# Factor rows of the interaction layer: read back from rows in memory, in place of parts, transposes and picks

### What is the reference?

```python
e = jnp.stack([tbl_f[ids[:, f]] for f in range(39)], axis=1)  # (1024, 39, 16), fp32
# layer 1: all products of two fields, summed with W0 (1521, 128), for each d of 16
z0 = einsum('bmd,bnd->bdmn', e, e).reshape(1024, 16, 39 * 39)
X1 = einsum('bdp,po->bod', z0, W0)
# layer 2: fields times layer-1 rows, summed with W1 (39 * 128, 128)
z1 = einsum('bmd,bnd->bdmn', e, X1).reshape(1024, 16, 39 * 128)
X2 = einsum('bdp,po->bod', z1, W1)
z = concatenate([X1, X2], axis=1).sum(-1)                      # (1024, 256)
h = relu(concatenate([z, dense_ctx], 1) @ W_top1 + b_top1)     # 272 -> 512
h = relu(h @ W_top2 + b_top2)                                  # 512 -> 256
y = h @ W_top3                                                 # 256 -> 1
```

### What was edited?

The steps, the 32 elements and layer 2 stay. 36 fields are gathered with 9 DMAs for each step, and 3 fields with 3 DMAs for each group of four steps (39 for 128 elements, 40 before). SP writes a step's embeddings to DRAM as rows of 512 values, one row for each field (three DMAs, one of them the first rows again behind the last), and, when these have landed, reads them back with ten DMAs: 120 rows of `first` (each field three times) and 120 rows of each of seven chunks of second factors, 120 x 8 x 2 KB = 1.97 MB. Parts, transposes on VectorE, picks, and the copy of `first` are gone; products are made in place in SBUF. Chunks are handled in pieces of 1, 2, 2 and 2, the first three pieces (five chunks) split high and low, the last as fp32. The warm-up matmuls, the order on each engine and the placing of the top layers change too.

```diff
...
-QUADS = 4
-SLOTS = 10
+MAIN, EXTRA = 36, 3
+SLOTS = MAIN * STEP // P
+GATHERS = EXTRA + GROUP * SLOTS
+EMBS = 6
...
-SPLIT = (0, 1, 3, 4)
-AHEAD = 3
-RING = 7
-EMBS = 3
+AGAIN_P = 96
+ROWS = NM + AGAIN_P * SLOTS // STEP
+SCRATCH = 4
+BANDS = 3
+CHUNKS = 7
+K = NM * BANDS
+PIECES = ((0,), (1, 2), (3, 4), (5, 6))
+SPLIT = 3
+NP = len(PIECES)
+ZS = 3
+SHARES = ((0, 32), (32, 40))
-L2_FIELDS = (5, 6, 2)
+L2_FIELDS = (4, 5, 4)
+TOP_BLOCKS = (3, 2, 1, 1)
...
-        first = sb("first", [P, 2, COLS])
-        products = sb("products", [P, RING, COLS])
-        high = sb("high", [P, len(SPLIT), COLS], F32R)
-        low = sb("low", [P, len(SPLIT), COLS], F32R)
-        small = sb("small", [P, 2, COLS], F32R)
+        extra = sb("extra", [P, 2, EXTRA, D])
+        first = sb("first", [P, ZS, COLS])
+        z = sb("z", [P, ZS, CHUNKS, COLS])
+        high = sb("high", [P, SPLIT_CHUNKS, COLS], F32R)
+        low = sb("low", [P, SPLIT_CHUNKS, COLS], F32R)
...
-        z_ps = [bank(f"z_ps{i}", COLS) for i in range(AHEAD)]
-        work_ps = bank("work_ps", COLS)
-        x1_ps = bank("x1_ps", COLS)
-        l2_ps = bank("l2_ps", COLS)
+        x1_ps = [bank(f"x1_ps{i}", COLS) for i in range(2)]
+        x_ps = bank("x_ps", BLOCKS * NM)
+        mlp_ps = [bank(f"mlp_ps{i}", 512) for i in range(2)]
...
+            def write(s):
+                at = s % SCRATCH
+                main = emb[:, s % EMBS, :, :].rearrange("p j d -> p (j d)")
+                sp.wait_ge(gathered[s % EMBS], 16 * SLOTS * (s // EMBS + 1))
+                sp.dma_start(x_d[at, 0:MAIN, :].rearrange("f (a e) -> (f a e)", e=D).rearrange("(p e) -> p e", p=P),
+                             main).then_inc(written, 16)
+                sp.dma_start(x_d[at, NM:ROWS, :].rearrange("f e -> (f e)").rearrange("(p e) -> p e", p=AGAIN_P),
+                             main[0:AGAIN_P, :]).then_inc(written, 16)
+                g = s // GROUP
+                sp.wait_ge(extra_gathered[g % 2], 16 * EXTRA * (g // 2 + 1))
+                p = s % GROUP * STEP
+                sp.dma_start(x_d[at, MAIN:NF, :].rearrange("k (b e) -> b k e", e=D),
+                             extra[p:p + STEP, g % 2, :, :]).then_inc(written, 16)
+            def load_rows(s, out, share, band, begin, count):
+                f0, f1 = share
+                base = x_d[s % SCRATCH, f0 + begin:f0 + begin + 1, :]
+                rows = bass.AP(base.tensor, base.offset,
+                               [[COLS, f1 - f0], [band * COLS, BANDS], [1, count * COLS]])
+                sp.dma_start(out[BANDS * f0:BANDS * f1, :], rows
+                             ).then_inc(loaded[s % ZS][0 if band == 0 else piece_of(begin)], 16)
+            def piece_of(c):
+                return next(i for i, p in enumerate(PIECES) if c in p)
+            def load(s):
+                sp.wait_ge(written, 16 * WRITES * (s + 1))
+                if s == 0:
+                    sp.wait_ge(zeros_written, 16 * SCRATCH)
+                if s >= ZS:
+                    sp.wait_ge(used, NP * (s - ZS + 1))
+                    sp.wait_ge(x_turned, s - ZS + 1)
+                for share in SHARES:
+                    load_rows(s, first[:, s % ZS, :], share, 0, 0, 1)
+                for piece, chunks in enumerate(PIECES):
+                    for share in SHARES:
+                        load_rows(s, z[:, s % ZS, chunks_of(piece), :].rearrange("p c e -> p (c e)"), share, CHUNKS,
+                                  chunks[0], len(chunks))
...
+            for s in range(STEPS):
+                if s >= SCRATCH:
+                    for piece in range(NP):
+                        old = s - SCRATCH
+                        sp.wait_ge(loaded[old % ZS][piece], 16 * loads_of(piece) * (old // ZS + 1))
+                write(s)
+                load(s)
+                if s < W1_LOADS:
+                    m = slice(s * W1_FIELDS, min((s + 1) * W1_FIELDS, NF))
+                    sp.dma_start(w1_sb[:, m, :], w1.rearrange("(m n) o -> n m o", n=NO)[:, m, :]
+                                 ).then_inc(w1_loaded, 16)
...
+            for g in range(GROUPS):
+                pool.wait_ge(ids_ready, min(g + 1, 2))
+                if g >= 2:
+                    pool.wait_ge(written, 16 * WRITES * GROUP * (g - 1))
+                for k in range(EXTRA):
                     pool.indirect_dma_start(
+                for s in range(GROUP * g, GROUP * (g + 1)):
+                    if s >= EMBS:
+                        pool.wait_ge(written, 16 * WRITES * (s - EMBS + 1))
+                    for j in range(SLOTS):
+                        at = EXTRA + s % GROUP * SLOTS + j
+                        pool.indirect_dma_start(
+                            emb[:, s % EMBS, j, :], None, tables,
+                            bass.IndirectOffsetOnAxis(ap=rows_at[:, g, at:at + 1].bitcast(U32), axis=0),
+                        ).then_inc(gathered[s % EMBS], 16)
...
-            def pick_first(s):
...
-            def pick(s, c):
...
-            def layer1(s, c):
...
+            def layer1(s, piece):
+                out_ps = x1_ps[s % 2]
+                if piece == 0 and s >= 2:
+                    pe.wait_ge(x1t_ready, s - 1)
+                if piece < SPLIT:
+                    pe.wait_ge(split_low, SPLIT * s + piece + 1)
                 else:
+                    pe.wait_ge(made, NP * s + piece + 1)
+                for c in PIECES[piece]:
+                    start, stop = c == 0, c == CHUNKS - 1
+                    if piece < SPLIT:
+                        nc.tensor.matmul(out_ps[:, :], ws_h[0:K, c, :], high[0:K, c, :], start=start, stop=False)
+                        nc.tensor.matmul(out_ps[:, :], ws_l[0:K, c, :], high[0:K, c, :], start=False, stop=False)
+                        last = nc.tensor.matmul(out_ps[:, :], ws_h[0:K, c, :], low[0:K, c, :], start=False, stop=stop)
+                    else:
+                        last = nc.tensor.matmul(out_ps[:, :], ws_a[0:K, c, :], z[0:K, s % ZS, c, :],
+                                                start=start, stop=stop)
                 last.then_inc(used, 1)
...
             def turn_x(s):
-                pe.wait_ge(first_ready, s + 1)
-                if s:
-                    pe.wait_ge(prod_ready, 2 * s)
+                pe.wait_ge(made, NP * s + 1)
+                if s:
+                    pe.wait_ge(xb_ready, s)
                 for g in range(BLOCKS):
-                    last = nc.tensor.transpose(x_ps[:, g * NM:(g + 1) * NM], first[0:NM, s % 2, g * P:(g + 1) * P],
-                                               eye[0:NM, 0:NM])
+                    last = nc.tensor.matmul(x_ps[:, g * NM:(g + 1) * NM], first[0:K, s % ZS, g * P:(g + 1) * P],
+                                            pick[0:K, :], start=True, stop=True)
                 last.then_inc(x_turned, 1)
...
+                u, blocks = top_blocks_in(s)
+                if i < len(blocks):
+                    top_layers(u, blocks[i])
             pe.wait_ge(consts_loaded, 16 * CONSTS)
+            for i in range(96):
+                nc.tensor.matmul(x1_ps[0][:, 0:P], eye[:, :], eye[:, :], start=True, stop=True)
+            pe.wait_ge(ws_ready, 3)
             for s in range(STEPS):
+                if s:
+                    turn_x1(s - 1)
                 fill(s, 0)
                 if s:
                     multiply_layers(s - 1, 0)
                 layer1(s, 0)
+                turn_x(s)
                 if s:
                     multiply_layers(s - 1, 1)
                 layer1(s, 1)
+                fill(s, 1)
                 layer1(s, 2)
+                fill(s, 2)
                 layer1(s, 3)
...
             nc.scalar.copy(ws_h[:, :, :], ws_a[:, :, :]).then_inc(ws_ready, 1)
             for s in range(STEPS):
+                if s:
+                    copy_x1(s - 1)
+                    copy_x1t(s - 1)
+                end_fill(s, 0)
                 round_high(s, 0)
+                if s:
+                    copy_prod(s - 1, 0)
                 round_high(s, 1)
+                if s:
+                    copy_prod(s - 1, 1)
+                round_high(s, 2)
                 end_fill(s, 1)
+                if SPLIT > 3:
+                    round_high(s, 3)
                 end_fill(s, 2)
             end = STEPS - 1
+            copy_x1(end)
...
-            def part_rest(s):
...
-            def part_low(s):
...
-            def turn_parts(s):
...
+            def multiply_fields(s, piece):
+                at = chunks_of(piece)
+                n = len(PIECES[piece])
+                dve.wait_ge(loaded[s % ZS][piece], 16 * loads_of(piece) * (s // ZS + 1))
+                nc.vector.tensor_tensor(z[0:K, s % ZS, at, :], z[0:K, s % ZS, at, :],
+                                        first[0:K, s % ZS, :].unsqueeze(1).broadcast_to([K, n, COLS]),
                                         ALU.mult).then_inc(made, 1)
+            def take_low(s, piece):
+                at = chunks_of(piece)
```

(166 more changed lines are left out.)

229 lines of the change are left out of this document (42 added, 187 removed).

### Where does the old version spend its time?

How to read it: one execution, slowest core, us unless ns; L and a number is a source line. 1 busy time by engine, 2 the same in 40 slices (tenths; PEclk the granted TensorE clock), 3 DMA queues, 4 the chain that set the end, 5 groups by cost and what they waited for, 6 DMA issues and landing times. The chain is left out here.

```text
span 475.0 us, 6894 instructions
## 1 busy us (share of the span) xinstructions
PE 437.5 (92%) x2398; PEld 288.3 (61%) x2436; DVE 321.1 (68%) x522; ACT 232.0 (49%) x437; POOL 307.3 (65%) x324
## 2 busy tenths in 40 slices
PE   4477798999999999999999999999999999999997
PEld 1133444676466656666567656676566665666696
DVE  3375788778887873778787774587787775477500
ACT  1233555555645553455555554455555555455422
POOL 6777777777777777777777777777777777200000
PEclk9799799999999999999999999999999999999999
DMA  4029000000000000000000000000000000000000
GB/s 146 6 55 269 9 7 8 6 7 7 8 7 7 8 7 8 7 9 6 8 7 8 6 9 6 8 6 8 7 8 7 7 7 7 3 1 2 0 1 0
DMA packets 13852, 8.40 MB, mean 18 GB/s; under 512 B 6517, under 2 KB 11898, under 8 KB 13818
## 3 DMA queue, kind: packets, MB, share of 16 engines
q0 software_dynamic: 10240, 2.58, 6.2%
q1 hardware_dynamic: 3578, 5.39, 4.0%
HBM read 7.94 MB, written 0.00 MB: 17 GB/s over the span
## 5 line engine op out<-in xcount | busy, mean ns | idle before, releaser
L271 POOL DMA_INDIRECT emb<-in_tables,rows_at x320 | 307.1, 960 | 99.8 <-issue 97.2
L606 DVE TENSOR_TENSOR products<-z_ps,first 128x512 f32<-128x512 f32 x224 | 150.9, 686 | 23.7 <-PE z_ps L287 20.6
L621 DVE TENSOR_TENSOR low<-products,high 128x512 fp32r<-128x512 f32 x128 | 88.4, 690 | 36.2 <-ACT high L484 32.9
L484 ACT CAST high<-products 128x512 fp32r<-128x512 f32 x128 | 79.4, 621 | 27.5 <-DVE products L606 27.5
L353 PEld LDWEIGHTS l_ps<-prod,w_sb 128*128 128x128 f32 x624 | 79.8, 192 | 4.6
L353 PE MATMUL l_ps<-prod,w_sb 128*128 128x128 f32 x624 | 80.3, 275 | 0.5
L287 PE MATMUL z_ps<-x,select 128*128 128x512 bf16 x194 | 66.4, 395 | 6.6 <-DVE x L596 4.4
L301 PE MATMUL x_ps<-high,ws_h 128*128 128x512 f32 x128 | 62.7, 490 | 0.7 <-DVE low L621 0.7
L505 ACT COPY prod<-prod_ps 128x640 f32<-128x640 f32 x64 | 44.4, 694 | 38.3 <-PE prod_ps L337 38.3
L306 PE MATMUL x_ps<-products,ws_a 128*128 128x512 f32 x128 | 60.5, 594 | 0.0
L337 PE MATMUL prod_ps<-xb,x1t 64*128 64x160 f32 x512 | 52.7, 325 | 2.9 <-DVE products L606 1.1
(11 more groups left out here) (56 smaller groups left out, 387.2 us busy)
## 6 DMA issues: line engine op xcount, KB each, us to landing
emb<-in_tables,rows_at POOLq DMA_INDIRECT x320, 2.3
weights<-in_wt SPq DMA_DIRECT2D x2, 512.0 KB, 10.1
select_f<-in_select SPq DMA_DIRECT2D x1, 512.0 KB, 3.3
ws_a<-in_w0a SPq DMA_DIRECT2D x1, 448.0 KB, 4.5
ws_b<-in_w0b SPq DMA_DIRECT2D x1, 448.0 KB, 5.6
idx<-in_ids SPq DMA_DIRECT2D x1, 140.0 KB, 5.5
eye<-in_eye SPq DMA_DIRECT2D x1, 64.0 KB, 3.1
dense_sb<-in_dense SPq DMA_DIRECT2D x1, 64.0 KB, 6.3
```

Source lines behind the costliest of these rows:

```text
L271: pool.indirect_dma_start(emb[0:rows, s % EMBS, j, :], None, tables, bass.IndirectOffsetOnAxis(ap=rows_at[0:rows, s, j:j + 1].bitcast(U32) ...
L484: nc.scalar.copy(high[:, i % len(SPLIT), :], products[:, n % RING, :]).then_inc(split_high, 1)
L606: nc.vector.tensor_tensor(products[:, n % RING, :].rearrange("p (b d) -> p b d", d=D), z_ps[n % AHEAD][:, :].rearrange("p (d b) -> p b d", ...
L621: nc.vector.tensor_tensor(low[:, i % len(SPLIT), :], products[:, n % RING, :], high[:, i % len(SPLIT), :], ALU.subtract).then_inc(split_lo ...
```

### What were the times without the change?

| What | Before |
|---|---|
| Median of three runs | 478.46 us (478.03 to 478.63) |
| Profiled execution: time, span | 476.81 us, 475.0 us |
| Mean granted TensorE clock | 0.986 |
| Busy: PE, DVE, ACT, POOL | 437.5, 321.1, 232.0, 307.3 us |
| First pick of a step (L280), first and last start | 20.2 and 435.8 us |
| First product on DVE (L606) | starts at 21.52 us |
| A gather (L271): busy in the trace, median issue to landing | 0.96 us, 2.3 us |
| Loads ahead of the loop | 512 KB in 3.3 us, the next two of 448 KB landed 4.5 and 5.6 us after issue |
| Issue of one of these loads on SP | 0.41 to 0.43 us |
| DMA, mean over the span | 18 GB/s |

### Did it help?

New time over old: 1.1006, so slower.

The changed kernel takes 526.37 us (median of four runs, 525.23 to 527.86) against 478.38 us before: a ratio of 1.1006, 95% interval 1.0974 to 1.1037. It is slower by 48 us, above the stated range. Its profiled execution took 527.9 us, span 525.9 us, mean granted clock 0.942.

A forecast was written before the change was run, and what follows sets the result against it. A chain of copies, turn and rounding at each step's head was to outweigh TensorE's saved work: 32 steps 437 us against 428 (+9), write and read-back +8, together +17, about 495 us. Predicted 494 us, 472 to 520; slower 0.73.

The forecast's parts named there:

- SP's whole round 9 to 10 us: it hides: SP's queue each step: the round, with reading 1.97 MB at 5.5 to 7 us, stays hidden at 9 to 10 us.
- The top layers fill bubbles: Top layers on TensorE: they fill part of the idle time in steps, costing 24 us in place of about 36.
- The chain at the head of a step: TensorE awaits sums' copy and copy back (0.59 us each), then ScalarE rounds: steps 13.3 us with layer-2 sums, 12.4 without.
- TensorE's work falls by 1.4 us a step: TensorE in each step: eight picks and the small chunk's matmul go, one split chunk comes, about 1.4 us less work.
- 312 gathers need about 396 us and still do not bind: GpSimd's gathers, one every 1.27 us: 312 take about 396 us and do not limit the kernel.
- Start: Ahead of the loop: writing the rows and reading them back adds about 8 us.
- reads that stretch gathers: GpSimd beside the row reads: if reads lengthen gathers, the kernel is slower still, 520 us; no chance of its own given.

The follow-up runs named there:

- free rows: Changed kernel with factor rows read from the embedding tables, same bytes, waiting for neither gathers nor writes, output not the reference's: 501.85 us, ratio 1.048.
- the better order: Changed kernel with first piece ahead of the sums' copies, all roundings ahead of product copies: 526.81 us; with rows from the tables, writes five steps behind, 482.68 us.

### Why was the prediction wrong?

The changed kernel took 526.4 us; 494 us were forecast, 472 to 520. The direction was right, the size was not. Times of steps are taken from ScalarE's copy of the layer-1 sums, which ends each step; "the first eight steps" lie between the first and the ninth copy, "the later 23" between the ninth and the last.

- **The main cause of the 48 us, as shown:** two losses of about the same size. Rows come late in the first eight steps, and the new order puts waits into every step. When the same bytes were read from the embedding tables, so that reads waited for no gather and no write, the kernel took 501.9 us: late rows cost 24.5 us, the rest remained. When, besides, a step's first matmuls went ahead of the copies of the sums and all roundings ahead of the copies of products, it took 482.7 us, with the last result on the engines at 450 us. That order with the real rows took 526.8 us, no gain: behind the order's waits stand the gathers, at 14.4 us a step.
- **Where the 32 us over the forecast lie** (an estimate, from the forecast's own 12.4 and 13.3 us a step, 24 us for the top layers and 8 us ahead of the loop): 18 us in the first eight steps, 10 us in the later 23, 3 us at the start.
- **"SP's whole round 9 to 10 us: it hides":** this is the step that failed, and it holds the 18 us. In the first eight steps the round took 12.6 to 16.4 us. Reading 1.97 MB, put at 5.5 to 7 us, took about 10 us by its packets; ten reads took 6.7 us to issue (0.67 us each, where 0.43 us was seen for plain loads before); the next writes landed 4 to 6 us after their issue. Six of these rounds also had a load of 512 KB or more of later weights between reads and writes, which the forecast's sum did not have: they took 14.9 to 16.4 us, the next two rounds without any load 12.6 and 12.2 us. The first eight steps took 120.3 us instead of 102.2 us before; with reads that waited for nothing, 104.8 us.
- **The top layers fill bubbles:** this failed as well, and it is the 10 us of the later steps. Forecast 24 us in all in place of 36 us. The four steps that hold one set took 64.1 us against 51.9 us for four without, 12 us more, 37 us for the three sets; before, by the same reckoning, 31 us.
- **The chain at the head of a step:** right in mechanism and size. Forecast 13.3 us for a step with layer-2 sums and 12.4 us for one without; measured 13.23 and 12.23 us. With the other order, and reads that waited for nothing, TensorE's idle time in the later 23 steps fell from 41.2 to 9.6 us.
- **TensorE's work falls by 1.4 us a step:** right in sign, not in size. It fell by 11.5 us in the later 23 steps, 0.5 us a step. Part went to the fields' turn, now a plain fp32 matmul over 120 rows in eight recorded parts, 0.98 us instead of 0.44 us for a transpose of 40 rows; the prediction has no term for it.
- **"312 gathers need about 396 us and still do not bind":** the time is wrong, and that they do not bind held for the changed kernel only because other waits were longer. They took 459 us, 1.47 us each instead of 1.26. A gather that starts while VectorE runs an instruction with both operands in SBUF is held until this ends (107 gathers, 1.57 us each, all ending 0.8 us behind it); the others took 0.94 to 0.96 us. With nine tenths of the reads left out the mean stayed at 1.18 us, so it is not the traffic. In the later 23 steps free rows gained nothing (336.4 us against 335.9 us), so the gathers cost the changed kernel little; they took away what the better order would have won. The prediction did name reads that stretch gathers, with 520 us; it was not the reads that stretched them.
- **Start:** 8 us forecast, 10.9 us measured, by the first copy of the sums; with reads that waited for nothing, 3.3 us.
- **The clock:** TensorE's granted clock was 0.71 on average between 30 and 107 us, where it waited for rows, then 1.00 until 146 us and 0.98 behind 160 us; with reads that waited for nothing it was 0.96 from 30 to 107 us. It was not what set the pace: of the 120.3 us of the first eight steps 118.5 us lie between SP's first reads of step 0 and of step 8, and SP never waited there for TensorE to free a buffer. At most the 2 us between these figures are the clock's.
- **Left open:** how much of the 18 us the weight loads between reads and writes cost. The kernel was not run with these loads elsewhere.

### What carries over to other kernels?

Write the round of the queue that feeds a loop as its own sum: issues, the time the bytes take, the landing of writes queued behind one's own reads, other loads on the same queue, and the waits, and compare it with the step, as for an engine. When two limits lie within a few per cent of each other (here 14.3 us a step for gathers, 14.6 us for the step), lifting one alone shows little or nothing; test them alone and together. Moving an operand from PSUM to SBUF can slow an engine that does not touch it: look at what the others' instructions cost beside the new ones, and sort them by what runs when they start, not by a mean. And a new order can carry the wait to another place; follow every in-order engine through the whole step before it counts as a test.

### What did the runs show of the hardware that was not expected?

Reads with three bands of rows as source took SP 0.67 us each to issue, plain loads 0.43 us. A gather on GpSimd takes 0.94 us; one that started while VectorE ran an instruction with both operands in SBUF ended 0.8 us after that instruction, in 107 of 107 cases in the changed kernel and 16 of 18 in the kernel before, so up to 2.0 us beside instructions of 1.2 us and up to 1.4 us beside those of 0.69 us. VectorE instructions of the same shape that read one operand from PSUM held up none of 75. A gather that had started before the VectorE instruction was, as a rule, not held: all the others together took 0.95 to 0.97 us. Reading at 144 GB/s in the later steps slowed neither matmuls nor VectorE nor gathers: with the reads left out, the 23 steps took 336.4 us instead of 335.9 us.
